# Normalised rows on ScalarE, single products in the first maxima, and a projection copied out ahead of its sums

**Profiler page.** One profiled execution on the slowest core, in us unless ns is written; L12 is line 12 of the kernel. 1 busy time (PEld: TensorE's weight loads), 2 busy tenths in 40 slices (PEclk: granted clock), 3 DMA queues, 4 the chain that ended last, 5 costly groups with the idle time before them and its releaser, 6 DMA issues. The chain is left out here.

```text
span 1552.5 us, 34013 instructions
## 1 busy us (share of the span) xinstructions
PE 1384.9 (89%) x12848; PEld 931.6 (60%) x12848; DVE 1093.6 (70%) x2581; ACT 881.5 (57%) x1252; POOL 473.5 (30%) x399
## 2 busy tenths in 40 slices
PE   1787359999999999899999999689999999999967
PEld 1666124444344344344444443489999999999967
DVE  3454889998899899899999980156666665665635
ACT  2233007776677677677777778345565555565532
POOL 7742215777654224400000000112222122122215
PEclk8788559999999999999999999899999999999989
DMA  3574452644436765523333100676565565565685
GB/s 110 176 203 176 95 168 74 94 98 104 92 80 172 195 195 135 156 54 49 48 49 42 14 9 12 249 226 153 149 162 152 150 162 151 150 163 149 152 215 188
DMA packets 201824, 200.68 MB, mean 129 GB/s; under 512 B 83823, under 2 KB 174625, under 8 KB 200515
## 3 DMA queue, kind: packets, MB, share of 16 engines
q1 hardware_dynamic: 175010, 131.53, 35.2%
q0 software_dynamic: 26656, 66.99, 14.8%
HBM read 133.89 MB, written 68.77 MB: 131 GB/s over the span
## 5 line engine op out<-in xcount | busy, mean ns | idle before, releaser
L938 ACT ACTIVATE probs<-sc 128x1024 f32<-128x1024 f32 x512 | 522.9, 1025 | 217.0 <-PE sc L854 159.7
L971 DVE CUSTOM_DVE_ANT_0 biased<-sm,bias_qk 128x512 bf16<-128x512 f32 x576 | 374.6, 689 | 44.9 <-PE sm L811 37.8
L1121 PE MATMUL gu<-w_all,x_hi 128*128 x1136 | 291.1, 329 | 1.8 <-DVE x_lo L1224 1.1
L811 PE MATMUL sm<-stack 62*128 62x512 f32 x1024 | 236.2, 457 | 39.2 <-DVE rowmax L974 18.8
L838 PE MATMUL sc<-stack 64*128 64x512 f32 x1024 | 259.1, 502 | 12.8 <-DMA stack<-maxT 12.8
L974 DVE TENSOR_REDUCE rowmax<-sm 128x1 f32<-128x512 f32 x384 | 247.5, 686 | 10.2 <-PE sm L811 4.1
L1097 POOL DMA_INDIRECT sum_dram<-ys,row_of x71 | 110.1, 1551 | 400.7 <-ACT ys L1197 400.7
L838 PEld LDWEIGHTS sc<-stack 64*128 64x128 f32 x1024 | 96.4, 185 | 221.7 <-issue 189.3
L1121 PEld LDWEIGHTS gu<-w_all,x_hi 128*128 128x128 f32 x1136 | 201.0, 189 | 2.8 <-issue 2.7
L1237 DVE TENSOR_TENSOR h_lo<-ht,h_hi 128x384 fp32r<-128x384 f32 x142 | 72.6, 553 | 158.7 <-ACT h_hi L1190 158.7
L1121 PE MATMUL gu<-w_all,x_lo 128*128 x568 | 183.5, 323 | 0.0
(11 more groups left out here) (171 smaller groups left out, 1934.3 us busy)
## 6 DMA issues: line engine op xcount, KB each, us to landing
wd_raw<-w_dn_in SPq DMA_DIRECT2D x142, 384.0 KB, 3.8
stack<-qk_dram SPq DMA_DIRECT2D x192, 128.0 KB
qk_dram<-w_gu SPq DMA_DIRECT2D x32, 512.0 KB, 3.2
w_raw<-w_gu_in POOLq DMA_DIRECT2D x8, 1408.0 KB, 6.5
w_split<-w_all POOLq DMA_DIRECT2D x4, 2816.0 KB, 12.8
w_all<-w_split POOLq DMA_DIRECT2D x4, 2816.0 KB, 24.4
xs_dram<-w_gu POOLq DMA_DIRECT2D x18, 512.0 KB, 3.1
xs<-xs_dram SPq DMA_DIRECT2D x71, 128.0 KB, 3.1
```

The costliest lines, as they stand in the source:

```text
L811: nc.tensor.matmul(sm[:, slot, :], stacks[buf][rows, 0, hp, P * j:P * j + P], stacks[buf][rows, 1, hp, HALF * half:HALF * half + HALF], st ...
L938: nc.scalar.activation(probs[:, step % 2, 2 * hp:2 * hp + 2, :], sc[:, 2 * hp:2 * hp + 2, :], ACT.Exp, scale=1.0 / SCALE_INV).then_inc(sem ...
L971: nc.vector.tensor_tensor_reduce(biased[:, slot], sm[:, slot, :], table, 1.0, LOWEST, ALU.add, ALU.max, to).then_inc(sem["ring_free"], 1)
L1121: last = nc.tensor.matmul(gu[:, 2 * j + which, 0:IC], x[:, k, :], w_all[:, bass.ds(e * (2 * GK) + at, IC)], start=(i == 0), stop=(i == 3 * ...
```

**Timings so far.**

| what | us |
|---|---|
| median of 3 runs | 1554.04 (1549.27 to 1554.92) |
| profiled execution, its span | 1554.42, 1552.5 |
| TensorE busy | 1384.9 (89%) |
| VectorE busy | 1093.6 (70%) |
| ScalarE busy | 881.5 (57%) |
| GpSimd busy | 473.5 (30%) |
| first product of the projection starts | 19.60 |
| ScalarE copy of 128x256, tail | 0.38 |
| ScalarE eviction of 128x512, projection | 0.69 |
| last expert scatter, issue to landing | 10.12 |

**Reference program.**

```
xn  = layernorm(x)
q, k, v = xn @ Wq.T + bq, xn @ Wk.T + bk, xn @ Wv.T + bv       # 16 heads of 16
s   = q @ k.T / 4 + sigmoid(et_gate) * time_bias[clip(j - i + 62, 0, 124)] + is_gate
att = (softmax(s) @ v) @ Wo.T + bo
p   = softmax(xn @ w_router.T); top two experts, their p scaled to sum 1
ffn = sum over the two: p_e * (silu(xn @ w_gate[e].T) * (xn @ w_up[e].T)) @ w_down[e].T
out = x + att + ffn
```

**Change tried.** ScalarE writes the normalised rows as x times rstd plus a new value nmr (minus mean times rstd, by VectorE) instead of GpSimd; the weight loads get semaphores of their own, and the first memory fill moves from GpSimd to VectorE. In the first pass of maxima a product takes one ring bank at a time. GpSimd adds bo to x in three parts and stores that as the start of the sums, during attention. The expert results have two buffers. In the tail ScalarE copies each pair of projected tiles to the SBUF, which frees the bank, and VectorE (even pairs) and GpSimd (odd pairs) add the sums there; the last context load is issued after the first sums.

```diff
+            def normalise(c):                                   # ScalarE
+                act.wait_ge(sem["nmr_ready"], c + 1)
+                for a in range(4):
+                    last = nc.scalar.activation(mem["xn"][:, c * 4 + a, :], xbuf[:, c % 2, a], ACT.Identity,
+                                                bias=nmr[:, c % 2, a:a + 1], scale=rstd[:, c % 2, a:a + 1])
+                last.then_inc(sem["xn_ready"], 1)
             def chunk(c):                                       # ScalarE
+                if c + 1 < NC:
+                    normalise(c + 1)
...
             def invert(c):                                      # VectorE
                 dve.wait_ge(sem["std_ready"], c + 1)
+                if c >= 2:
+                    dve.wait_ge(sem["xn_ready"], c - 1)
                 nc.vector.reciprocal(rstd[:, c % 2], std[:, c % 2]).then_inc(sem["rstd_ready"], 1)
+                dve.wait_ge(sem["rstd_ready"], c + 1)
+                nc.vector.scalar_tensor_tensor(out=nmr[:, c % 2], in0=mean[:, c % 2], scalar=-1.0, in1=rstd[:, c % 2],
+                                               op0=ALU.mult, op1=ALU.mult).then_inc(sem["nmr_ready"], 1)
             def chunk(c):
-                if c + 1 < NC:
-                    invert(c + 1)
...
+                if c + 2 < NC:
+                    invert(c + 2)
...
-            normalise(2)                                        # GpSimd
             fixed_rows(nc, mem, sem, 0)
             pool.wait_ge(sem["bias_spread"], 16 * 6)
             pool.wait_ge(sem["bias_stored"], 16)
             nc.gpsimd.memset(mem["v_tail"][:], 1.0).then_inc(sem["ones_ready"], 1)
-            for c in range(3, NC):
-                normalise(c)
-                if c == 4:
-                    fixed_rows(nc, mem, sem, 1)
+            fixed_rows(nc, mem, sem, 1)
...
+            for i in range(XPARTS):                             # GpSimd, in attention
+                pool.dma_start(x, rows(io["x"])[:, part]).then_inc(sem["x_staged"], 16)
+                pool.wait_ge(sem["x_staged"], 16 * i + 16)
+                nc.gpsimd.tensor_tensor(x, x, bo.unsqueeze(1).to_broadcast([P, n, D]), ALU.add)\
+                    .then_inc(sem["bo_added"], 1)
+                pool.dma_start(rows(mem["sum_dram"])[:, part], x).then_inc(sem["sums_set"], 16)
...
-                for s, slot in enumerate(take_slots(2)):        # TensorE, maxima
+                slots = take_slots(2) if together else [None, None]
+                for s in range(2):
+                    slot = slots[s] if together else take_slots(1)[0]
...
             for n in range(0, MAXIMA, 2):
-                maxima(0, n)
+                maxima(0, n, together=False)
             for n in range(0, 4 * LEAD, 2):
-                maxima(1, n)
+                maxima(1, n, together=False)
...
+        def take(j):                                            # tail, ScalarE
+            act.wait_ge(sem["proj_done"], 2 * j + 2)
+            nc.scalar.activation(t["proj"][:, 2 * j:2 * j + 2, :], self.op[:, 2 * j % 4:2 * j % 4 + 2, 0:D], ACT.Copy)\
+                .then_inc(sem["proj_taken"], 1)
...
-                pe.wait_ge(sem["res_ready"], (n - 4) // 2 + 1)  # tail, TensorE
+                pe.wait_ge(sem["proj_taken"], (n - 4) // 2 + 1)
...
+    def result(self, engine, j):                                # tail: VectorE even j, GpSimd odd j
+        engine.wait_ge(self.sem["proj_taken"], j + 1)
+        engine.wait_ge(self.sem["sums_loaded"][j // 2], 16)
+        engine.tensor_tensor(self.t["proj"][:, pair, :], self.t["proj"][:, pair, :], self.t["sums"][:, pair, :], ALU.add)\
+            .then_inc(self.sem["res_odd" if j % 2 else "res_even"], 1)
```

More of the change, by code:

```diff
@@ L70 @@
 PIECE = 256
+XPARTS = 3
+BEHIND = 6
 HALF_AT = NI * P - IC
@@ L144, in phase_project @@
         rstd = sb("rstd", [P, 2, 4], FP32)
+        nmr = sb("nmr", [P, 2, 4], FP32)
         bqk = sb("bqk", [P, 4], FP32)
@@ L181, in _ @@
             sp.dma_start(mem["ident"][:], io["ident"]).then_inc(sem["ident_loaded"], 16)
-            sp.dma_start(wqk, io["w_qk"]).then_inc(sem["weights"], 16)
-            sp.dma_start(wvr, io["w_vr"]).then_inc(sem["weights"], 16)
+            sp.dma_start(wqk, io["w_qk"]).then_inc(sem["wqk_loaded"], 16)
+            load(1)
+            sp.dma_start(wvr, io["w_vr"]).then_inc(sem["wvr_loaded"], 16)
             sp.dma_start(bqk[:], io["b_qk"]).then_inc(sem["weights"], 16)
             sp.dma_start(bv[:], io["b_v"].partition_broadcast(P)).then_inc(sem["weights"], 16)
-            load(1)
             sp.dma_start(masks, io["masks"]).then_inc(sem["masks_loaded"], 16)
@@ L210, in _ @@
         def _(pool):
[L211 to L217, removed]
             pool.dma_start(gates[:, 0:1], io["et_gate"].partition_broadcast(2)).then_inc(sem["gates_loaded"], 16)
@@ L224, in _ @@
                                io["time_bias"][0:1, at:at + 1].partition_broadcast(2)).then_inc(sem["bias_loaded"], 16)
-            nc.gpsimd.memset(mem["v_head"][:], 1.0).then_inc(sem["ones_ready"], 1)
-            normalise(0)
             link, _ = linker(pool, sem["bias_chain"])
@@ L240, in _ @@
             pool.dma_start(mem["bias_dram"].rearrange("c s e t -> s c e t"), bias_parts[:]).then_inc(sem["bias_stored"], 16)
-            normalise(1)
             rise = mem["bias32_dram"]
@@ L300, in chunk @@
             def chunk(c):
+                if c + 1 < NC:
+                    normalise(c + 1)
+                if c == 0:
+                    act.wait_ge(sem["weights"], 32)
                 for m in range(4):
@@ L313, in chunk @@
                         root(c + 2)
[L315 to L319, removed]
             act.wait_ge(sem["gates_loaded"], 32)
             nc.scalar.activation(sig[:, 0:1], gates[:, 0:1], ACT.Exp, scale=-1.0).then_inc(sem["sig_ready"], 1)
+            root(0)
+            normalise(0)
+            act.wait_ge(sem["wqk_loaded"], 16)
+            nc.scalar.activation(wqk_hi[:], wqk, ACT.Copy).then_inc(sem["w_hi"], 1)
             root(1)
+            x_hi(0)
+            act.wait_ge(sem["wvr_loaded"], 16)
+            nc.scalar.activation(wvr_hi[:], wvr, ACT.Copy).then_inc(sem["w_hi"], 1)
             for c in range(NC):
@@ L394, in chunk @@
                     values(c, a)
+                if c + 2 < NC:
+                    invert(c + 2)
+            nc.vector.memset(mem["v_head"][:], 1.0).then_inc(sem["ones_ready"], 1)
             raw_stats(0)
@@ L398, in _ @@
             invert(0)
[L399 to L402, removed]
             raw_stats(1)
             statistics(1)
+            dve.wait_ge(sem["w_hi"], 1)
+            nc.vector.tensor_tensor(wqk_lo[:], wqk, wqk_hi[:], ALU.subtract).then_inc(sem["w_lo"], 1)
+            invert(1)
+            x_lo(0)
+            dve.wait_ge(sem["w_hi"], 2)
+            nc.vector.tensor_tensor(wvr_lo[:], wvr, wvr_hi[:], ALU.subtract).then_inc(sem["w_lo"], 1)
             dve.wait_ge(sem["sig_ready"], 1)
@@ L446, in chunk @@
                         x_T(c + 1)
+                if c == 0:
+                    pe.wait_ge(sem["w_lo"], 2)
                 for a in range(4):
@@ L458, in _ @@
             x_T(0)
-            pe.wait_ge(sem["w_lo"], 2)
+            pe.wait_ge(sem["w_lo"], 1)
             for c in range(NC):
@@ L754, in _ @@
                 .then_inc(sem["w_late"], 16)
+            rows = lambda dram: dram[0:NTOK].rearrange("(n p) d -> p n d", p=P)
+            bo = mem["w_raw"][XPARTS][:, 0:D]
+            pool.dma_start(bo, io["b_o"].partition_broadcast(P)).then_inc(sem["bo_loaded"], 16)
+            for i in range(XPARTS):
+                part = slice(i * NT // XPARTS, (i + 1) * NT // XPARTS)
+                n = part.stop - part.start
+                x = mem["w_raw"][i][:, 0:n * D].rearrange("p (n d) -> p n d", n=n)
+                pool.dma_start(x, rows(io["x"])[:, part]).then_inc(sem["x_staged"], 16)
+                pool.wait_ge(sem["x_staged"], 16 * i + 16)
+                if i == 0:
+                    pool.wait_ge(sem["bo_loaded"], 16)
+                nc.gpsimd.tensor_tensor(x, x, bo.unsqueeze(1).to_broadcast([P, n, D]), ALU.add)\
+                    .then_inc(sem["bo_added"], 1)
+                pool.wait_ge(sem["bo_added"], i + 1)
+                pool.dma_start(rows(mem["sum_dram"])[:, part], x).then_inc(sem["sums_set"], 16)
+            pool.wait_ge(sem["sums_set"], 16 + 16 * XPARTS)
             for e in range(E):
@@ L770, in _ @@
                     pool.wait_ge(sem["w_stored"], 16 * (slot + 1))
-            rows = lambda dram: dram[0:NTOK].rearrange("(n p) d -> p n d", p=P)
-            pool.dma_start(rows(mem["sum_dram"]), rows(io["x"])).then_inc(sem["sums_set"], 16)
             pool.wait_ge(sem["w_late"], 16)
-            pool.wait_ge(sem["sums_set"], 32)
+            pool.wait_ge(sem["sums_set"], 16 + 16 * XPARTS)
         def maxT_slot(u):
@@ L801, in take_slots, with maxima @@
                 return [n % NRING for n in range(ring[0] - count, ring[0])]
```

(53 more changed lines are left out.)

**Effect.** The kernel now needs 4.8% less time.

The changed kernel took 1477.97 us (median of 4 runs, 1475.54 to 1482.23) against 1553.46 us before (4 runs, 1549.27 to 1554.92): a ratio of 0.952, with a 95% interval of 0.949 to 0.955, or 75 us less. The profiled execution took 1482.23 us, 72.2 us less than that of before.

What follows compares the result with a forecast made beforehand. TensorE was taken to set the pace, fed late by other engines. Savings of 40 (projection), 7 (first maxima) and 9 (tail), less 2 (attention), made 54 us, giving 1500 us, range 1484 to 1516.

Steps and rivals of the forecast that it cites:

- 40 in the projection: Projection: with waits for GpSimd's rows gone and the clock mostly full, its end moves from near 151; about 40 us saved.
- 7 in the first maxima: First maxima: single products lift VectorE from 8.20 us busy of 10 to about 95%; of some 54 us, 7 saved.
- 9 in the tail: Tail: the 11.64 us gap goes, the last copy and GpSimd's last sum give back about 2 us; 9 saved.
- 2 lost in attention: Attention: staging x with the bias costs GpSimd an estimated 20 us; VectorE may lose 2 us to it.
- The main cause: Projection: TensorE waits for GpSimd's rows, 15.20 us before the first transposes, 14.11 before the second, 2.80 in a later chunk.
- The first product: Start of the projection: the first product should start near 15 instead of 19.6 us.
- a chunk: Projection: one chunk put at 11.5 us, bounded by TensorE near 10 and by the stores; eight end near 107 us.
- the 1.6 estimated: Projection: the rows cost ScalarE an estimated 1.6 us a chunk, on an engine busy 5 us of 15.
- One small step in the projection: Projection, chunk five: it waits for GpSimd's mask rows and ones, about 4 us.

**Why the prediction was wrong in size.**

The forecast was 1500 us, from 1484 to 1516, by a sum of 54 us saved: 40 in the projection, 7 in the first maxima, 9 in the tail, 2 lost in attention. The kernel took 1477.97 us, 75 us less than before, outside the range. Two terms failed: attention, forecast 2 us slower and seen 8.6 us faster, and the first maxima, forecast at 7 us and seen at 13.1. In the two profiled executions the span fell by 72.1 us, 18.1 more than the sum; 10.6 of these are attention, 6.1 the first maxima, and the projection, the experts and the tail together give the 1.4 left. Part of the size differs from one comparison to the next: when both kernels ran again, the change saved 66.5 us (1548.77 to 1482.29 us, ratio 0.958).

**The main cause was named rightly.** The chunks of the projection waited for normalised rows that GpSimd wrote between pieces of its bias work, 49.6 us in all, 15.2 of them before the first. With the rows on ScalarE the last value product started at 108.3 in place of 151.2 us, 42.9 us sooner, of which routing gave back 1.7: about 41 of the 72 us, against the 40 forecast. With the rows alone put back on GpSimd it started at 142.5 us and TensorE waited 47.2 us for GpSimd again; the kernel took 1514.80 us. The projection as it was before ended at 144.6, 148.1 and 151.2 us in three profiles, so the saving has a spread of some microseconds. The first product came at 15.0 us (forecast near 15), and a chunk took (108.3 - 15.0) / 8 = 11.7 us (forecast 11.5). The rows went to an engine that had time: ScalarE had been busy 5 us of 15, and they cost it 2.06 us a chunk, not the 1.6 estimated.

Of the 38.3 us between the first and the last product 15.1 are TensorE's clock: the same products took 96.94 us at a mean granted clock of 0.82 and 81.85 us at 1.00. Before, the clock fell to 0.50, 1.2 GHz, seven times in the projection, first within the 14.11 us wait for rows; after, it stayed at its upper level of 2.4 GHz in the profiled execution, and fell twice for a few microseconds in a second one. The Trainium skill, "TensorE: Matmul & The Clock Gate", section "What's actually happening", has the array throttled by default and released by activity. The trace agrees on the activity, with 0.50 from 27.8 us, within that wait, to 44.8 us, and 1.00 throughout the projection after; it does not show the default, as the rows read 1.00 over the first 19.6 us of the kernel before, in which TensorE was busy for 1.94.

One small step in the projection missed: the fifth chunk was to wait about 4 us for GpSimd's mask rows and ones. It did not; the ones were ready at 50.5 us, ahead of it. A wait of 3.06 us stood in the third chunk instead, where small instructions of VectorE ended only with GpSimd's fill of those ones.

**The first maxima were mis-sized.** The forecast took VectorE as busy 82% of the time, let it rise to 95%, and applied that to 54 us: 7 us. The single products alone made the kernel 12.9 us faster, and the stretch fell from 59.7 to 46.4 us. Two things were missed. Back-to-back instructions overlap: one shown as 0.69 us is followed by the next 0.61 us after its start, so the busy share of a stretch with gaps hides part of the gain. And the stretch was 59.7 us, not 54. The sum that fits is read from the pace: two maxima took 1.57 us in pairs and 1.20 us singly, and 38 times 0.37 us is 14 us.

**Attention was forecast with the wrong sign.** Staging x on GpSimd was to cost VectorE 2 us; the units became 8.6 us shorter instead. VectorE did not slow: the 30 maxima that it took beside GpSimd's three additions (18 us in all) needed 0.69 us each, as all others did. The step that failed is that the forecast looked at engines and not at the unit ends. Each unit's scores need its row maxima, sent by four small loads just ahead of the unit's end. In the kernel before TensorE waited 12.8 us for them in seven units, after the change 4.0 us in three. Such a wait costs more than its length: behind waits of 2.3, 3.4 and 4.0 us the units before took 50.4, 51.6 and 51.8 us, where most took 46 to 47, and at each of the three the granted clock fell to 0.50.

The loads come late when GpSimd's large transfers are under way on the same DMA engines. In the eight profiles of kernels that do not send the maxima earlier, TensorE waited 1.4 us or more at 15 of the 27 unit starts at which such a transfer, of 1.3 MB or more, ran between these loads and the first score, and at 2 of the 101 others. With each unit's maxima transposed half a step, about 1.4 us, earlier, the waits for their loads were gone and the units took 735.4 in place of 740.9 us; the time fell from 1482.29 to 1478.03 us, with overlapping intervals. One of the waits of the kernel before, 3.97 us at 657 us, stood while its one copy of x ran, from 645 to 665 us, and the change removes that copy; but the same copy met no unit end in the kernel before with single products, and its units took 749.3 us all the same, with three waits beside transfers of weights.

So where the transfers fall against the unit ends is not designed, and seven programs took 733 to 754 us for the 16 units: 753.9 us with the staged sums and new tail alone, with one wait of 7.52 us behind a staged load, and 733.2 us in the changed kernel with rows on GpSimd. That the 8.6 us went by position, and not by a part of the change, is read from this spread; no run shows it alone. Nor do the waits, 8.8 us fewer, account for the 8.6 us in full: with the clock behind them they were worth more, and the changed kernel has one long unit of 51.1 us without such a wait, whose cause was not found. Whether staging also has a mean effect is not settled: with one copy of x in its place (the output bias left out) the kernel took 1487.50 us beside 1482.29 us, with overlapping intervals.

**The tail held.** 9 us were forecast and 8.4 us seen. The new tail, two result buffers and staged sums alone made the kernel 8.2 us faster, with the tail down from 56.8 to 47.1 us. The products no longer wait for the sums; the last instruction of an engine is a sum on GpSimd, from 1474.20 us for 1.72.

**What to carry to other kernels.**

Size a stage by its pace, the start-to-start time of the engine that sets it, and not by its busy share: overlapping instructions make the busy share too high where there are gaps. When the waits of TensorE go, price its work in that stage at the full clock as well; here that was 15 of 38 us. Small loads that a stage needs at its start deserve slack of a few microseconds against large transfers, or a change elsewhere can move the time by some microseconds, by luck.

**What the runs showed of the hardware that was not expected.**

Some of VectorE's smallest instructions are held by GpSimd's large ones. On 128x4 values TENSOR_SCALAR took 0.17 us with GpSimd idle, and 1.56 us at 48.99 us in the changed kernel, ending at 50.55 us, where GpSimd's fill of v_tail (46.78 for 3.75 us) ended at 50.53. In the kernel before the same instruction took 1.58 us at 6.33 us and ended within 0.03 us of the end of GpSimd's first fill. Not every instruction is held: two TENSOR_TENSOR just ahead, at 48.73 and 48.80 us, took 0.16 us under the same fill, though each reads two inputs from the SBUF. One of 128x4 values at 25.32 us, beside a GpSimd TENSOR_TENSOR, which itself reads, took 1.67 us and ended within 0.02 us of it. The Trainium skill, "GPSIMD Engine Reference", section "1. Specifications", has GpSimd share its SBUF interfaces with VectorE, with contention for VectorE's instructions in a two-port mode or with two SBUF inputs. The trace agrees in that the held instructions ended with GpSimd's; under the fill it differs, as there the two with two SBUF inputs were not held, and no row shows an instruction's mode.

The same 16 units took from 733 to 754 us in seven programs. Six of these differ in the units only in GpSimd's transfers and additions and in when they start, and one sends its maxima half a step earlier. The Trainium skill, "DMA: Bandwidth & Descriptors", section "Issuing engines are not separate DMA queues", puts the transfers of all issuing engines on the same DMA engines. The trace agrees: TensorE waited 7.52 us for small loads of SyncE's queue while GpSimd's staged load ran and the DMA engines were busy to 0.92.
